# A two-layer adapter and expert kernel: first loads split over two DMA queues, first products reordered

## What was changed

Front: chunks 1 and 3 of layer 0's weight are issued by ACT, ahead of the labels; SP issues chunks 0 and 2, then waits for the labels, reads two of them into registers and issues the first two gathers itself, and only then `x`, layer 1's weights and the rest. The warm-up has 7 matmuls, not 10. Half of `g1_stack` is zeroed by DVE, half by ACT. `multiply_b0` moves ahead of the first scores, and `score0(0, 0)` waits for `m0`'s high copy, no longer for the copy of it. Middle: `ffn0(0)`, which gives the first `x1`, moves into the middle of `multiply_w1(2, 0)`; ACT and DVE handle `x1` before block (2, 0), and `side1(0, 0)` waits for the sum of block (2, 0), no longer of (2, 1). POOL's list stays. In the first pair `base1(0, 0)` goes ahead of `turn_gated1(0, 0)`. Tail: the last pair's products are reordered.

```diff
-    WARM = 10
+    WARM = 7
+    ZERO_AT = (0, 2592, B * NCAT)
 # SP
-            for k in range(KC):
+            for k in range(0, KC, 2):
                 sp.dma_start(w0_cat0_n[:, k, :], w0_cat0[:, k, :]).then_inc(w0_cat0_in[k], 16)
+            def gather_a0(b, label):
+                sp.dma_start(lora_a0_g[:, b:b + 1, :, :], lora_a0[bass.ds(label, 1)].rearrange("a p c r -> p a c r")
+                             ).then_inc(a0_gathered[b // 2], 16)
+            sp.wait_ge(labels_in, 16)
+            _, named0 = nc.values_load_multi_w_load_instructions(
+                labels_n[0:1, 0, 0:2], engines=(mybir.EngineType.SP,), min_val=0, max_val=L0 - 1)
+            for b in range(2):
+                gather_a0(b, named0[b])
             load_x(0)
             load_cat1_w1(0)
             for k in range(1, KC):
                 load_cat1_w1(k)
             sp.dma_start(cat1_w1_n[:, :, NFIRST:NW], cat1_w1[:, :, NFIRST:NW]).then_inc(w1_rest_in, 16)
-            sp.wait_ge(labels_in, 16)
 ...
-            sp.wait_ge(stack_zeroed, 1)
+            sp.wait_ge(stack_zeroed, len(ZERO_AT) - 1)
 # PE
             for k in range(KC):
                 multiply_w0(k)
+            multiply_b0()
+            pe.wait_ge(*high_of(F_M0_LAST))
+            score0(0, 0)
             pe.wait_ge(m0_copied, 1)
-            score0(0, 0)
             score0(0, 1)
             multiply_first_w1(0)
             multiply_first_w1(1)
-            multiply_b0()
 ...
-            multiply_w1(2, 0)
+            multiply_w1(2, 0, range(KC // 2))
             pe.wait_ge(exp_b0_low, 1)
             ffn0(0)
+            multiply_w1(2, 0, range(KC // 2, KC))
             multiply_w1(2, 1)
-            pe.wait_ge(*low_of(F_M1[2][1]))
+            pe.wait_ge(*low_of(F_M1[2][0]))
             side1(0, 0, range(KC - 1))
 ...
-                turn_gated1(p, 0)
-                base1(p, 0, late if p > 0 else range(KC))
+                if p > 0:
+                    turn_gated1(p, 0)
+                    base1(p, 0, late)
+                else:
+                    base1(p, 0, range(KC))
+                    turn_gated1(p, 0)
 ...
             side1(p, 1, range(1, KC // 2))
-            ffn1(p - 1, 1)
             adapt_side1(p, 0)
             side1(p, 1, late)
+            ffn1(p - 1, 1)
             base1(p, 0, early)
             turn_u1(p, 1)
+            turn_gated1(p, 0)
             base1(p, 0, late)
+            adapt_side1(p, 1)
             adapt_base1(p, 0)
-            turn_gated1(p, 0)
-            adapt_side1(p, 1)
-            base1(p, 1, early)
             ffn1(p, 0)
-            base1(p, 1, late)
+            base1(p, 1, range(KC - 1))
             adapt_base1(p, 1)
             turn_gated1(p, 1)
+            base1(p, 1, range(KC - 1, KC))
             ffn1(p, 1)
 # ACT
+            def zero_stack(n):
+                a, b = ZERO_AT[n:n + 2]
+                copy(g1_stack[:, :, :].rearrange("u b n -> u (b n)")[:, a:b], zero[0:U1, :].to_broadcast([U1, b - a])
+                     ).then_inc(stack_zeroed, 1)
+            for k in range(1, KC, 2):
+                act.dma_start(w0_cat0_n[:, k, :], w0_cat0[:, k, :]).then_inc(w0_cat0_in[k], 16)
             act.dma_start(labels_n[0:1, :, :], labels.rearrange("(a l) b -> a l b", a=1)).then_inc(labels_in, 16)
-            act.wait_ge(labels_in, 16)
-            (two labels into registers, two gathers of lora_a0)
             act.wait_ge(zero_filled, 1)
-            copy(g1_stack[:, :, :].rearrange("u b n -> u (b n)"), zero[0:U1, :].to_broadcast([U1, B * NCAT])
-                 ).then_inc(stack_zeroed, 1)
+            zero_stack(0)
 ...
             high_first(0)
+            act.wait_ge(g0_filled, 1)
+            copy(g0[:, :], bank_x1_u1[0:U0, 0:SIDE]).then_inc(g0_high, 1)
             copy_u0(0, 0)
+            high_first(1)
             copy_u0(0, 1)
-            high_first(1)
             high_first(2)
             high_first(3)
-            (g0's copy)
 ...
-            high_m1(2, 0)
             high_x1(0, 0)
             high_x1(0, 1)
+            high_m1(2, 0)
 # DVE
             dve.memset(warm[:, :], 1.0).then_inc(warm_filled, 1)
+            dve.memset(g1_stack[:, :, :].bitcast(F32).rearrange("u b n -> u (b n)")[:, ZERO_AT[1]:ZERO_AT[2]], 0.0
+                       ).then_inc(stack_zeroed, 1)
 ...
-            for k in range(KC):
-                low_w1(k, k, 0, NFIRST)
+            low_w1(0, 0, 0, NFIRST)
             (g0's low part)
+            for k in range(1, KC):
+                low_w1(k, k, 0, NFIRST)
 ...
-            sum_m1(2, 0)
             sum_x1(0, 0)
             sum_x1(0, 1)
+            sum_m1(2, 0)
```

More of the change, by code:

```diff
@@ L239, in _ @@
             for b in range(2, B):
-                sp.dma_start(lora_a0_g[:, b:b + 1, :, :],
-                             lora_a0[bass.ds(named0[b - 2], 1)].rearrange("a p c r -> p a c r")
-                             ).then_inc(a0_gathered[b // 2], 16)
+                gather_a0(b, named0[b - 2])
             sp.dma_start(b_base_n, b_base.rearrange("(a n) -> a n", a=1)).then_inc(b_base_in, 16)
             sp.wait_ge(*low_of(F_G1 + 1))
-            sp.wait_ge(stack_zeroed, 1)
+            sp.wait_ge(stack_zeroed, len(ZERO_AT) - 1)
             for n, (_, part) in enumerate(PASSES):
@@ L694, in high_first @@
                 copy(cat1_w1_s[HIGH][:, k, 0:NFIRST], cat1_w1_n[:, k, 0:NFIRST]).then_inc(cat1_w1_high, 1)
-            act.dma_start(labels_n[0:1, :, :], labels.rearrange("(a l) b -> a l b", a=1)).then_inc(labels_in, 16)
-            act.wait_ge(labels_in, 16)
[L698 to L703, removed]
+            def zero_stack(n):
[4 more added lines that the diff above has]
+                act.dma_start(w0_cat0_n[:, k, :], w0_cat0[:, k, :]).then_inc(w0_cat0_in[k], 16)
+            act.dma_start(labels_n[0:1, :, :], labels.rearrange("(a l) b -> a l b", a=1)).then_inc(labels_in, 16)
             act.wait_ge(zero_filled, 1)
-            copy(g1_stack[:, :, :].rearrange("u b n -> u (b n)"), zero[0:U1, :].to_broadcast([U1, B * NCAT])
-                 ).then_inc(stack_zeroed, 1)
+            zero_stack(0)
             filled(F_M0)
@@ L711, in _ @@
             high_first(0)
+            act.wait_ge(g0_filled, 1)
+            copy(g0[:, :], bank_x1_u1[0:U0, 0:SIDE]).then_inc(g0_high, 1)
             copy_u0(0, 0)
+            high_first(1)
             copy_u0(0, 1)
-            high_first(1)
             high_first(2)
             high_first(3)
-            act.wait_ge(g0_filled, 1)
-            copy(g0[:, :], bank_x1_u1[0:U0, 0:SIDE]).then_inc(g0_high, 1)
             high_u0(0, 0)
```

## The computation

```python
# x: (8, 128, 512) fp32. Labels: (8,) in 0..4 for layer 0, (8,) in 0..15 for layer 1
def cond0(x, weight, bias, lora_A, lora_B, label):        # layer 0, rank 32
    return x @ weight.T + bias + (x @ lora_A[label]) @ lora_B.T * 0.5
def ffn0(x, route_w, A, Bw):                              # 8 experts, rank 16, top 1
    logits = x @ route_w.T
    v, i = top_k(logits, 1)
    return sum_e(one_hot(i) * v * (x @ A[e].T) @ Bw[e].T)
def cond1(x, label, W, lora_A, lora_B):                   # layer 1, rank 16
    return x @ W + (x @ lora_A[label]) @ lora_B[label]
def ffn1(x, W_base, b_base, W_router, A, B):              # 8 experts, top 2
    p, i = top_k(softmax(x @ W_router.T), 2)
    combine = one_hot(i) * p / sum(p)
    return x @ W_base.T + b_base + sum_e(combine * (x @ A[e].T) @ B[e].T) * 2
x = x + ffn0(cond0(x, ...), ...)
x = x + ffn1(cond1(x, ...), ...)
```

## The kernel as it stood

| | |
|---|---|
| median of 3 runs | 100.07 us (98.76 to 100.08) |
| the profiled execution's own time | 99.71 us |
| its span | 97.6 us |
| PE busy | 88.8 us (91%) |
| PEld busy | 85.2 us (87%) |
| DVE, ACT, POOL busy | 55.5, 38.9, 19.5 us |
| mean granted clock | 0.983 |

### Its profile

How to read it: one execution, slowest core, us unless ns; L and a number is a source line. 1 busy time by engine, 2 the same in 40 slices (tenths; PEclk the granted TensorE clock), 3 DMA queues, 4 the chain that set the end, 5 groups by cost and what they waited for, 6 DMA issues and landing times.

```text
span 97.6 us, 1712 instructions
## 1 busy us (share of the span) xinstructions
PE 88.8 (91%) x588; PEld 85.2 (87%) x588; DVE 55.5 (57%) x194; ACT 38.9 (40%) x96; POOL 19.5 (20%) x48
## 2 busy tenths in 40 slices
PE   5999299999989869999599999999999999999960
PEld 5998299999889869998499999989999989999940
DVE  0342413939968950405865945865945868937630
ACT  0299617364382730332242416152416155022340
POOL 7204200000089992450400020030020110000000
PEclk9999966999999999999999999999999999999999
DMA  2999999820001999940000560202000302000215
GB/s 29 375 317 374 414 370 325 329 70 28 0 0 24 156 104 117 100 144 0 3 0 0 77 252 0 108 0 108 0 0 0 114 0 108 0 0 3 81 44 197
DMA packets 6476, 10.67 MB, mean 109 GB/s; under 512 B 691, under 2 KB 3507, under 8 KB 6468
## 3 DMA queue, kind: packets, MB, share of 16 engines
q1 hardware_dynamic: 6178, 10.44, 38.8%
q10 hardware_dynamic: 290, 0.13, 0.5%
HBM read 7.44 MB, written 2.10 MB: 98 GB/s over the span
## 4 chain that ended last, share of the span: by engine, by line
PE 60%; DVE 20%; DMA 9%; ACT 3%; issue 3%; ACTq 2%; POOL 0%
PE acc L365 33%; PE layer L435 11%; DMA lora_a_g<-in_lora_a_dram 7%; PE layer L365 6%; PE bank_x_u L365 3%; DVE gated L835 2%; PE layer L357 2%; DVE top_at L831 2%; DVE u_t L794 1%; DVE gated L880 1%; PE bank_gated L365 1%; DVE gate L833 1%; DVE m_f L819 1%; DVE cat_w_s L794 1%; DMA labels_n<-in_labels_dram 1%
## 5 line engine op out<-in xcount | busy, mean ns | idle before, releaser
L365 PE MATMUL acc<-m_b,x_t 128*128 128x408 f32 x84 | 17.9, 356 | 1.1 <-DVE m_f L819 1.1
L365 PEld LDWEIGHTS acc<-m_b,x_t 128*128 128x128 f32 x84 | 15.0, 188 | 1.5 <-DVE m_f L819 1.3
L365 PE MATMUL acc<-cat_w_s 128*128 128x392 f32 (+1 forms) x96 | 16.3, 322 | 0.0
L365 PEld LDWEIGHTS acc<-cat_w_s 128*128 128x128 f32 x96 | 15.3, 196 | 0.2 <-DVE cat_w_s L794 0.2
L435 PE MATMUL layer<-m,x_t 128*128 128x168 f32 x64 | 11.5, 330 | 1.9 <-POOL m L301 1.9
L365 PE MATMUL acc<-m_a,x_t 128*128 128x256 f32 x84 | 12.1, 286 | 0.0
L435 PEld LDWEIGHTS layer<-m,x_t 128*128 128x128 f32 x64 | 10.3, 205 | 2.1 <-DVE m L897 2.1
L365 PEld LDWEIGHTS acc<-m_a,x_t 128*128 128x128 f32 x84 | 11.2, 190 | 0.1
L313 POOL CAST m_b<-lora_g 128x64 fp32r<-128x64 f32 x8 | 2.4, 294 | 31.3 <-PE acc L365 31.3
L794 DVE TENSOR_TENSOR cat_w_s<-cat_w_n,cat_w_s 128x904 fp32r<-128x904 f32 (+1 forms) x5 | 5.4, 1122 | 4.5 <-ACT cat_w_s L636 4.5
L636 ACT ACTIVATE x_t<-x_f 128x512 fp32r<-128x512 f32 x8 | 5.1, 633 | 5.0 <-DVE x_f L847 4.7
(11 more groups left out here) (109 smaller groups left out, 152.5 us busy)
## 6 DMA issues: line engine op xcount, KB each, us to landing
x_t<-in_x_turned_dram SPq DMA_DIRECT2D x4, 512.0 KB, 6.1
cat_w_n<-in_cat_w_dram SPq DMA_DIRECT2D x4, 452.0 KB, 8.0
out_dram<-y SPq DMA_DIRECT2D x7, 256.0 KB, 2.0
w_cat_n<-in_w_cat_dram SPq DMA_DIRECT2D x4, 340.5 KB, 3.8
g_stack<-g SPq DMA_DIRECT2D x3, 324.0 KB
cat_w_n<-in_cat_w_dram SPq DMA_DIRECT2D x1, 512.0 KB, 10.0
lora_g<-in_lora_dram SPq DMA_DIRECT2D x8, 64.0 KB, 4.9
exp_b_n<-in_exp_b_dram SPq DMA_DIRECT2D x1, 512.0 KB, 5.5
```

The costliest lines, as they stand in the source:

```text
L365: last = pe.matmul(dst, left[a], right[b], start=start and n == 0, stop=stop and n == 2, skip_group_check=True)
```

## A guess before measuring

TensorE, busy 88.8 of 97.6 us, was taken to bound the kernel. Front 1.8, middle minus 0.3, first pair 1.0 and tail 0.5 sum to 3.0 us, giving 97.1; allowing for a lower clock, 97.3 us, range 95.8 to 99.2.

## Timing with the edit

The kernel now needs 3.4% more time.

The changed kernel takes 102.42 us (median of 4 runs, 101.03 to 102.52), the kernel before 99.45 us beside it; the ratio is 1.0337, interval 1.0277 to 1.0398. The forecast was 97.3 us. The profiled span is 100.2 us against 97.6, the mean granted clock 0.983 in both.

The account below looks back on a forecast made before the run.

Parts of the forecast that it names:

- this wait would change its owner: Middle, first side product: its wait passes to POOL, whose list ends 0.3 us later; counted as minus 0.3 us.
- 0.2 us for a lower clock: Middle: a lower clock may come with the wait, moving the likeliest time from 97.1 to 97.3 us.
- Front: 1.8 us forecast: Start to layer 1's adapter product: new load order and fewer warm matmuls start that product near 22.5, not 24.34; gain 1.8 us.
- landed by 20.5 us: Front: layer-1 gathers, issued at 14 to 18 us, arrive by 20.5, so two splits allow the adapter product near 22.5.
- The weight product was to end over a microsecond sooner: Front, layer 0: two load queues and fewer warm matmuls end the weight product over a microsecond sooner.
- First pair: 1.0 us forecast: TensorE between 42 and 56 us: the base product fills the idle wait for the first gate; gain 1.0 us.
- Tail: 0.5 us forecast: Last pair: the last routing, at 91.05 behind the other side's low part, starts about 0.5 us sooner; the end follows.
- adverse branch: Front: labels a microsecond or more later than thought, adapter product at 24.8, clock kept low; ends at 99.6 us.

## Looking back

### Why the prediction was wrong

The forecast was 97.3 us; 102.42 us was measured, 3.4% slower than before.

**Main cause: the first side product waits longer, and the clock falls behind that wait.** The change puts the first `x1` products (1.5 us of TensorE) inside block (2, 0) of the weight product, so that block's low part reaches POOL later, and POOL makes it ahead of the adapter columns which the first side product needs. TensorE idles 2.04 us there, was 1.12, and from 1.2 us after it resumes runs for about 3.5 us at a granted clock of 0.50. With only this middle part undone the kernel took 99.95 us; with only POOL's two placements of adapter columns moved ahead of that low part, 99.36 us; with the wait filled by products that compute nothing, 101.29 us. The traces divide the loss in 1.1 us of later start and 1.5 us of clock; the second part is extra only against executions of the kernel before that have no low clock of their own at the scores.

The forecast saw that this wait would change its owner, to POOL, and put it at 0.3 us, with 0.2 us for a lower clock. What failed is the size of both terms. Counted from the start of the adapter product, POOL began the block's low part at 9.66 us, not 8.05, so 1.61 us later, about as long as the `x1` products take. It needed 0.39 us less for that part and the first adapter columns, and ended 1.22 us later, not 0.3. For the clock, the old trace showed a dip behind 1.93 us of idle, 3.7 us at 0.67: by that row a dip costs 1.2 us (my estimate), not 0.2; it measured 1.5.

**Front: 1.8 us forecast, 0.35 us between the traces, and at full clock probably a loss.** I saw that the labels would queue behind two weight chunks, and placed the layer-1 gathers at 14 to 18 us; they were issued from 14.64 to 18.60. The step that failed came after: I had them landed by 20.5 us, but ACT could begin its split only at 21.71, and two splits of 1.14 and 1.05 us in a row end at 23.94. The labels' load took 4.71 us behind the chunks, and 1.20 us first on its queue in the kernel before; until the labels were there, SP issued nothing. The Trainium skill, "DMA: Bandwidth & Descriptors", section "Queues, rings and completion order", says that each DMA engine consumes the descriptors of one ring in order; by that rule a small load waits for the large ones ahead of it on its queue, and the trace agrees. With the labels first, and POOL's order mended, the kernel took 95.56 us against 99.36 us. The 0.35 us flatter the change, for the trace of before ran its first scores at half clock (3.62 us, against 2.52 in the changed kernel), and half of its executions don't. The changed kernel with the middle part undone runs at full clock and takes 99.95 us, 1.1 us over the kernel before at full clock (98.83 us). First pair and tail explain 0.35 us of that; about 0.8 us, an estimate, are left to the front. What the front gave in return is that its low clock at the scores is gone: none of the traces with the new front has one there.

**The weight product was to end over a microsecond sooner and ended 2 us later.** The forecast counted on two queues and fewer warm-up matmuls. But the last weight chunk came hardly sooner over two queues (DVE had copied it at 8.06 us, was 7.95), and the first came 1.28 us later (5.06, was 3.78). With 7 warm-up matmuls instead of 10, TensorE was through with them at 4.4 us and stood idle for 1.32 us. Then the product ran at a median of 414 ns a matmul, not 278. That slowness isn't part of the change: in the run with POOL's placements first the same code had a median of 278 ns after 0.97 us of idle, and in the one with the wait filled it was as fast after 1.25 us. It cost little, too: with POOL's placements first TensorE then waited 1.88 us for `x`, and the scores began at 12.16 instead of 12.44 us.

**First pair: 1.0 us forecast, 0.12 us lost.** I took the 1.00 us of idle before the first gate's transpose as time that the base product fills. It does fill that wait, but the idle time comes back as 0.41 and 0.62 us ahead of the next pair's two transposes. DVE makes the three gates one after the other, and the store product stands behind all three. The step that failed is taking the first wait for the one that ends last.

**Tail: 0.5 us forecast, 0.23 us lost.** The forecast had the last routing no longer wait behind DVE's split of the other side, which is so: it now waits for TensorE. But the new list also puts the previous pair's store product between the last side product and the transpose that routing needs. From the third pair's last routing, that transpose comes 6.25 us later instead of 5.70 (0.35 us of it is a new wait of TensorE ahead of the first side's adapter product, which had been moved forward too). So the last routing starts 7.69 us after that mark instead of 7.47. The step that failed is taking DVE's list as the only thing ahead of the last routing. The new order of the tail put alone on the kernel before lost as much, 0.24 us.

**The sum.** Every term was too kind, and two had the wrong sign. The forecast's adverse branch was built on late labels; they cost the gain of the front, but most of the loss, 2.6 of 3.4%, came from the middle, to which the forecast gave half a microsecond.

### What to carry to other kernels

When work is moved ahead on one engine, walk through the lists of all the others which feed the same consumer: an unchanged list, here POOL's, can turn the gain into a loss. A wait that is filled is worth nothing until you have found which wait ends last behind it. Put small loads that hold up an engine's list ahead of the large ones on their queue: a load of 0.1 KB delayed the adapter product by 3.4 us here. And look how often a dip of the clock comes in the kernel before: a trace that has it in one stage makes a change to that stage look better than it is.

### What the runs showed of the hardware

The granted clock fell to 0.50 behind an idle stretch of 2.04 us in the changed kernel (in three of four executions by their mean clock), 1.2 us after work had resumed, and not when idle products filled 1.95 us of it (none of four). But it didn't fall behind the same 2.04 us in the kernel before with the middle part alone, which had dipped at 12 us already, nor behind 1.88 us of idle ahead of the scores in the run with POOL's placements first; and behind the kernel before's 1.93 us it fell in the trace, while 15 of 33 executions had no such dip by their mean clock. So an idle stretch of about 2 us can bring the fall and need not; what else decides is open. The Trainium skill, "TensorE: Matmul & The Clock Gate", section "What's actually happening", says that half rate is the default and activity releases it, which fits the filled run as this trace shows it (1.00 from 34 to 42 us); it doesn't tell these cases apart.

The granted clock row doesn't show a slow start. It reads 1.00 from 5.5 to 9.6 us in the changed kernel and in the one with POOL's placements first, while TensorE issues 17 matmuls there in one and 36 in the other. It reads 1.00 at the very start, too, where the warm-up matmuls take 0.23 us each, and the same matmuls at 34 us, in the kernel where they fill the wait, take 0.12:

```profile
1.06 3.21 PE L538 MATMUL acc<-warm 128*128 128x128 f32 x14 [1.06 <-DVE warm L907]
34.03 1.95 PE L567 MATMUL acc<-warm 128*128 128x128 f32 x16
```
